# A two-layer transformer on one core: output turns of 36 columns, and grouped mask matmuls

## The edit

`turn_output` gives TensorE the identity's columns 0 to 8 of each group of 32 as the moving operand, 36 columns in place of all 128, in a plain matmul in place of a transpose; the turned tile is 36 columns wide in PSUM, and `normalise` reads it there. In `maxima`, a slot that holds the two narrow diagonal tiles (128 and 256 columns) forms both tiles' scores first, and then adds both masks with one group of four matmuls, whose moving operand is the triangle read twice and whose destination is two blocks of 128 columns. The second tile of the bank no longer carries the start flag. Slots with one diagonal tile keep their order.

```diff
+OW = HG * (DH + 1)
@@ maxima
-                                         K[r:r + MROW, keys_at(layer, c), n, 0:w], start=True, stop=(c < b))
-                    if c == b:
-                        for part_n in range(2):
-                            for j in (2 * pair, 2 * pair + 1):
-                                r, n = heads(g, j)
-                                last = pe.matmul(PS[:, S_BANKS + j, col + w - P:col + w], IDH[r:r + ROWS, part_n, :],
-                                                 CMH[r:r + ROWS, part_n, :], start=False, stop=(part_n == 1))
+                                         K[r:r + MROW, keys_at(layer, c), n, 0:w], start=(col == 0), stop=(c < b))
                     col += w
+                if c == b:
+
+                    two = len(steps)
+                    for part_n in range(2):
+                        for j in (2 * pair, 2 * pair + 1):
+                            r, n = heads(g, j)
+                            if two == 2:
+                                dst = PS[:, S_BANKS + j, :].rearrange("p (t n) -> p t n", t=2)[:, :, 0:P]
+                                src = CMH[r:r + ROWS, part_n, :].unsqueeze(1).broadcast_to([ROWS, 2, P])
+                            else:
+                                dst, src = PS[:, S_BANKS + j, col - P:col], CMH[r:r + ROWS, part_n, :]
+                            last = pe.matmul(dst, IDH[r:r + ROWS, part_n, :], src, start=False, stop=(part_n == 1))
                 last.then_inc(s_full, 1)
@@ turn_output
+                ones = IDF[:, :].rearrange("p (j c) -> p j c", j=HG)[:, :, 0:DH + 1]
                 for q in range(TPB):
-                    last = pe.transpose(PS[:, bank_of("out", u), q * P:(q + 1) * P], OT[:, q * P:(q + 1) * P], IDF[:, :])
+                    last = pe.matmul(PS[:, bank_of("out", u), q * OW:(q + 1) * OW], OT[:, q * P:(q + 1) * P], ones,
+                                     start=True, stop=True)
@@ normalise
-                o = bank(bank_of("out", u)).rearrange("p (q j c) -> p q j c", q=TPB, j=HG)
+                o = bank(bank_of("out", u))[:, 0:TPB * OW].rearrange("p (q j c) -> p q j c", q=TPB, j=HG)
```

## The program it belongs to

```python
x = x + _L0_attn_ref(_layernorm(x, axis=-1), L0_attn_w_qkv, L0_attn_w_o, L0_attn_log_scale)
x = x + _L0_ffn_ref(_layernorm(x, axis=-1), L0_ffn_w1, L0_ffn_b1, L0_ffn_w2, L0_ffn_b2)
x = x + _L1_attn_ref(_layernorm(x, axis=-1), L1_attn_W_q, L1_attn_W_k, L1_attn_W_v, L1_attn_W_o)
x = x + _L1_ffn_ref(_layernorm(x, axis=-1), L1_ffn_w_gate, L1_ffn_w_up, L1_ffn_w_down)
...
scores = jnp.einsum('bhqd,bhkd->bhqk', q, k) / math.sqrt(D_HEAD)
scores = jnp.where(causal[None, None], scores, -jnp.inf)
attn = jax.nn.softmax(scores, axis=-1)
out = jnp.einsum('bhqk,bhkd->bhqd', attn, v)
```

## The kernel as it stood

| what | value |
|---|---|
| time, median of 3 runs | 980.91 us |
| time of the profiled execution | 973.24 us |
| its span | 971.5 us |
| TensorE busy | 873.1 us (90%), 9317 matmuls |
| VectorE busy | 752.4 us (77%) |
| ScalarE busy | 711.3 us (73%) |
| GpSimd busy | 319.8 us (33%) |
| mean granted TensorE clock | 0.975 of full speed |
| mask matmuls (line 488) | 74.3 us, 1024 of them |
| output turns (line 552) | 21.3 us, 128 of them |

### One profiled run, no edit

The page is one execution under the profiler, slowest core; times in us unless marked ns, Lnnn a source line. Parts: engine busy times, 40 slices in busy tenths (PEclk is TensorE's granted clock), DMA queues, the critical chain, the costliest instruction groups (busy, mean ns, idle before and its releaser), DMA issues. The chain is left out here.

```text
span 971.5 us, 22985 instructions
## 1 busy us (share of the span) xinstructions
PE 873.1 (90%) x9317; PEld 348.1 (36%) x9317; DVE 752.4 (77%) x1027; ACT 711.3 (73%) x1372; POOL 319.8 (33%) x679
## 2 busy tenths in 40 slices
PE   2678899999989998999999999989999999999985
PEld 2444434333343332333333343333332332342332
DVE  5869777887867988788999978888999889970112
ACT  3547576877767877688888768876889768889851
POOL 7239733744615612164011236520110200120331
PEclk9779999998999999999999999999999999999997
DMA  4000000000000000000000000000000000000000
GB/s 114 1 2 2 2 2 2 2 2 1 2 3 1 2 2 2 2 2 2 2 3 2 3 2 2 2 1 13 3 2 2 2 12 3 2 4 2 1 8 16
DMA packets 8393, 5.67 MB, mean 6 GB/s; under 512 B 1376, under 2 KB 8160, under 8 KB 8288
## 3 DMA queue, kind: packets, MB, share of 16 engines
q1 hardware_dynamic: 7472, 4.13, 1.5%
q10 hardware_dynamic: 816, 0.08, 0.1%
HBM read 2.76 MB, written 1.05 MB: 4 GB/s over the span
## 5 line engine op out<-in xcount | busy, mean ns | idle before, releaser
L715 DVE TENSOR_REDUCE max_parts<-ps 128x2 f32<-128x1024 f32 (+3 forms) x640 | 650.4, 1057 | 109.3 <-PE ps L482 53.8
L927 ACT ACTIVATE exps<-ps 128x512 f32<-128x512 f32 (+1 forms) x1152 | 589.4, 575 | 108.2 <-PE ps L505 95.6
L534 PE MATMUL ps<-exps,v_all 128*9 128x256 f32 (+3 forms) x4352 | 336.9, 381 | 11.9 <-ACT out_turned L933 6.7
L505 PE MATMUL ps<-q_stacks,k_stacks 64*128 64x512 bf16 (+3 forms) x1280 | 255.6, 355 | 11.6 <-ACT exps L927 4.1
L482 PE MATMUL ps<-k_stacks,q_stacks 48*128 48x512 bf16 (+3 forms) x1280 | 242.7, 352 | 19.1 <-DVE max_parts L715 17.0
L505 PEld LDWEIGHTS ps<-q_stacks,k_stacks 64*128 64x128 bf16 x1280 | 72.4, 93 | 230.1 <-ACT exps L927 149.7
L1224 POOL TENSOR_SCALAR_AFFINE_SELECT exps<-exps 128x512 f32<-128x512 f32 x64 | 40.8, 638 | 256.8 <-ACT exps L927 256.7
L534 PEld LDWEIGHTS ps<-exps,v_all 128*9 128x9 f32 x4352 | 64.9, 88 | 167.2 <-issue 99.6
L482 PEld LDWEIGHTS ps<-k_stacks,q_stacks 48*128 48x128 bf16 x1280 | 65.9, 95 | 50.6 <-DVE max_parts L715 29.7
L1205 POOL CAST neg_max_bf<-neg_max 128x16 bf16<-128x16 f32 x32 | 7.1, 223 | 209.9 <-DVE neg_max L722 209.9
L488 PE MATMUL ps<-causal_halves,ident_halves 64*128 64x128 bf16 x1024 | 74.3, 221 | 0.0
(11 more groups left out here) (158 smaller groups left out, 680.4 us busy)
## 6 DMA issues: line engine op xcount, KB each, us to landing
q_stacks<-neg_max_rows SPq DMA_DIRECT2D x128, 3.0 KB
x_res<-in_L_attn_x SPq DMA_DIRECT2D x4, 256.0 KB, 5.2
out_x<-x_res SPq DMA_DIRECT2D x4, 256.0 KB, 2.3
w_t<-in_L_ffn_w SPq DMA_DIRECT2D x2, 256.0 KB, 5.7
w_qkv_sb<-in_L_attn_w_qkv SPq DMA_DIRECT2D x1, 192.0 KB, 4.6
w_gate_t<-in_L_ffn_w_gate SPq DMA_DIRECT2D x1, 192.0 KB, 5.1
w_up_t<-in_L_ffn_w_up SPq DMA_DIRECT2D x1, 192.0 KB, 5.1
w_down_t<-in_L_ffn_w_down SPq DMA_DIRECT2D x1, 192.0 KB, 5.0
```

Source lines behind the costliest of these rows:

```text
L505: last = pe.matmul(PS[:, bank_of("exp", 4 * e + j), col:col + BLK - q0], K[r:r + ROWS, keys_at(layer, kt // TPB), n, at:at + P], Q[r:r + R ...
L534: last = pe.matmul(PS[32 * j:32 * j + DH + 1, O_BANK, q0 + lo:q0 + hi], VX[:, layer, kt, HG * g + j, :], PR[:, (4 * e + j) % NPR, from_col ...
L715: last = dve.tensor_reduce(MX[:, c, q, 2 * pair:2 * pair + 2], PS[:, S_BANKS + 2 * pair:S_BANKS + 2 * pair + 2, col:col + w], AX.X, ALU.max)
L927: act.activation(PR[:, (4 * e + j) % NPR, 0:w], PS[:, bank_of("exp", 4 * e + j), 0:w], ACT.Exp, scale=SCALE)\
```

## A guess before measuring

TensorE was taken to bound the kernel. Masks were booked at 0 to 1 us and output turns at 6 us, of which some four fifths, 5 us, reach the end: 976.0 us from 980.91, range 970.5 to 980.5.

## Measured

The edit cost 0.96% of the run time.

The kernel became slower: 989.03 us (median of 4 runs, 987.85 to 991.51) against 979.72 us (median of 4 runs, 978.52 to 981.47), a ratio of 1.0096 with a 95% interval of 1.007 to 1.0122. The prediction was 976.0 us.

What follows compares the result with a forecast made beforehand.

Steps and rivals of the forecast that it cites:

- TensorE bounds the kernel: From 400 to 500 us TensorE is busy 96.97 of 100 us, against 88.11 for VectorE and 84.43 for ScalarE.
- the four fifths of the prediction: Share of the 6 us saved on TensorE in the output turns that was to reach the end: 5 us.
- the masks bring 0 to 1 us: Mask matmuls: four of 256 columns replace eight of 128, same columns; 0 to 1 us gained over 64 slot halves.
- The way named as the strongest to a slower kernel: Narrow score pairs adjacent, second pair's weight load exposed: 0.1 us for each of 64 slot halves, 6.4 us; 987 us.
- an output turn gets about 0.2 us shorter: Output turns, 36 columns instead of 128: about 0.2 us saved a turn, 6 us in all.
- its own two bounds, 3.8 and 11.2 us: Output turns' total saving: 3.8 us if weight loads set the pace, 11.2 us if only column time counts.
- 0.093 us for that pace: Output turn: spacing between starts of its four weight loads, from their 0.42 us span, giving 0.37 us a turn.

## Afterwards

### Why the prediction was wrong

**The main cause.** In these traces a plain fp32 matmul stands as two operations on TensorE, each with its own weight load, where an fp32 transpose stands as one. The change turned 128 transposes into 128 plain matmuls, and the trace shows 256 records in place of 128. A turn of four tiles holds TensorE for 1.01 us against 0.59 us, 13.4 us more over 32 turns. Making only the transpose a plain matmul, with all 128 columns kept, brought the time from 980.37 to 989.34 us, 9.0 us: nearly the measured loss of the change, 9.3 us (979.72 to 989.03 us). Doing each transpose twice, with no plain matmul in the turns, gave a turn of about the same length and 986.96 us against 979.11 us.

The Trainium skill says on the page "FP8 and Floating Point Precision", section "TensorE Precision Notes", that true fp32 takes four passes through the array. The trace shows two records for each call; whether each stands for two passes, no run here shows. The Trainium skill's page "TensorE: Matmul & The Clock Gate", section "Terms", calls the transpose mode four times faster for fp32. Here four plain matmuls of 128 columns, eight operations, held TensorE for 1.09 us and four transposes for 0.59 us; from start to start within a turn a plain matmul took 0.22 us and a transpose 0.11 us. That is about twice and not four times, and the measurement decides.

**"TensorE bounds the kernel" held; the share that reaches the end stays open.** Doubling work on TensorE alone moved the end. With doubled transposes, 7.85 of some 14 us more in the turns (0.44 us, times 32) reached it; with plain matmuls of 128 columns, 9.0 of 16 us (0.50 us); with the change, 9.3 of 13.4 us (0.42 us); with plain turns of 36 columns and the masks as before, 12.6 of the same 13.4 us. These shares go from 0.56 to 0.94, with the granted clock in them as well, so they neither bear out nor refute the four fifths of the prediction.

**That the masks bring 0 to 1 us held within what can be seen.** The mask part alone measured a ratio of 1.0006 (0.9977 to 1.0036), too wide to tell 0 from 1 us, and a half slot with two narrow tiles takes 0.48 us against 0.49. The same columns pass through the array. The way named as the strongest to a slower kernel, an uncovered weight load between the two short score pairs, did not happen: 0.17 us lie between the first scores and the masks, as much as the two score pairs took before (0.06 and 0.11 us).

**That an output turn gets about 0.2 us shorter is the step that failed.** The prediction scaled its four operations from 128 to 36 columns (0.14 us a turn), or held them at the pace of their loads (0.37 us), and in both cases counted four; it booked 6 us less on TensorE in 32 turns, where the middle of its own two bounds, 3.8 and 11.2 us, is 7.5 us. The turn became 0.42 us longer instead. There were eight operations, and they were not paid by columns: the eight loads span 0.97 us both with 36 columns and with 128. At 0.19 us for one load they start (0.97 - 0.19) / 7 = 0.11 us apart, the pace at which the transposes of 128 columns follow each other too. (The prediction read 0.093 us for that pace out of the span of four loads; in the turn that it read, they start 0.06, 0.11 and 0.11 us apart.) The whole turn differs by 0.08 us (1.01 against 1.09 us), and in the traces that lies between its first operation and its second, 0.13 against 0.21 us.

Whether it is the weight load or another cost of each operation that sets the pace of 0.11 us, the runs don't separate. The Trainium skill's page "TensorE: Matmul & The Clock Gate", section "LDWEIGHTS (loading the stationary operand)", has the load's time go by the columns of the stationary operand. These were 128 throughout, and with them the 0.97 us stayed when the moving columns changed, so far the trace agrees. But one load has 192 ns in the plain matmul and 140 ns in the transpose, both with 128 columns, so here the columns alone don't give its time.

**The trace before already showed it.** Two lines of the kernel before, a plain fp32 matmul (the output projection, 8 blocks of 4 tiles, so 32 calls) and the turn (32 turns of 4, so 128 calls), each as the view of one line gives it, with the durations of one record in ns (least, median, most):

```profile
L648 PEld LDWEIGHTS ps<-w_o_sb,att_t x64: 186/192/193, 122.7 to 948.7; 128*128 128x128 f32 x64
```

```profile
L552 PEld LDWEIGHTS ps<-ident_f,out_turned x128: 137/140/230, 88.0 to 945.5; 128*128 128x128 f32 x128
```

The plain matmul has 64 records for 32 calls and a load of 192 ns; the transpose has one record for each call and a load of 140 ns. After the change the turn has moved to the other kind, by both signs:

```profile
L560 PEld LDWEIGHTS ps<-ident_f,out_turned x256: 186/192/333, 87.4 to 962.8; 128*128 128x128 f32 x128
```

The prediction called the four transposes of a turn fp32 matmuls and did not ask whether a plain one costs the same. The mean duration of one record doesn't tell them apart (290 ns for the transpose, 287 for the plain matmul in the groups of TensorE). Dividing the counts by the calls of the program would have given the other sign: eight operations at the 0.11 us at which the four transposes follow each other are about 0.9 us, against 0.5.

### What to carry to other kernels

Count the records of a line against the calls of the program before scaling its cost: a plain fp32 matmul shows two for each call here, an fp32 transpose one. Don't scale a short fp32 matmul with a weight load of its own by its moving columns: 92 columns less were worth 0.08 us in eight operations here. And halving the number of mask matmuls, with equal columns through the array, brought nothing that the runs can see: 0.48 against 0.49 us.

### What was not expected of the hardware

TensorE's granted clock falls in this kernel to its lower level, 1.2 of 2.4 GHz, for some microseconds at changing places. The windows of the kernel after from 365 to 385 us (stretch, length, busy us and instructions of TensorE, its weight loads, VectorE, ScalarE and GpSimd, then granted clock, DMA share, GB/s):

```profile
365.00:370.00 5.00, 4.11 (x44) 0.94 (x36) 5.00 (x5) 0.94 (x2) 0.94 (x1) 1.00 0.01 2
370.00:375.00 5.00, 4.38 (x24) 1.85 (x23) 4.96 (x7) 3.91 (x9) 0.00 (x0) 0.75 0.01 3
375.00:380.00 5.00, 5.00 (x28) 0.62 (x27) 3.35 (x4) 2.92 (x6) 0.00 (x0) 0.57 0.00 0
380.00:385.00 5.00, 5.00 (x55) 1.45 (x52) 4.59 (x5) 4.42 (x9) 0.00 (x0) 1.00 0.00 0
```

An output turn runs at 371.75 us here, TensorE having had short waits for VectorE's maxima and ScalarE's exponentials (0.19 to 0.40 us each), and the matmuls behind it are stretched: eight product records of 512 columns take 1.89 us against 1.05 in the kernel before, whose profiled execution has no dip in this stage. It is tempting to hold the longer turns responsible. But the kernel with only the masks changed, whose turns are those of before, has the same dip at the same stage:

```profile
365.00:370.00 5.00, 4.46 (x19) 1.48 (x19) 4.71 (x7) 3.77 (x9) 0.00 (x0) 0.64 0.00 0
370.00:375.00 5.00, 5.00 (x32) 0.80 (x28) 4.11 (x4) 3.30 (x8) 0.00 (x0) 0.68 0.00 0
375.00:380.00 5.00, 5.00 (x54) 1.48 (x52) 4.59 (x5) 4.58 (x10) 0.00 (x0) 1.00 0.02 3
```

That execution took 979.57 us at a mean clock of 0.965, about the median of the kernel before. And two kernels were slower without a lower clock: the four runs with doubled transposes took 986.38 to 988.24 us at 0.969 to 0.972, and the four with plain matmuls of 128 columns 987.88 to 989.83 us at 0.969 to 0.971, where the kernel before had 0.955 to 0.970. So such a loss comes without a lower clock. The clock does go with the time of single executions: of 13 runs of the kernel before on one chip, the slowest took 987.2 us at the lowest clock, 0.955, and the fastest 973.9 us at the highest, 0.970.

What stays open: plain turns of 36 columns alone took 992.93 us, and of 128 columns 989.34 us, without overlap of their runs, although the narrow turn is 0.08 us shorter. The clock was lower in all four runs with narrow turns, 0.957 to 0.964 against 0.969 to 0.971. At the 13.3 us for 0.015 of those 13 runs, the difference of the two means, 0.009, would be some 8 us (an estimate), enough for the 3.6 us between them. That the narrow turns pull the clock down is argued and not shown, as the kernel before reached 0.955 too. Open as well is why the full change, with the same narrow turns, took 989.03 us and not 992.93, when the masks alone showed no gain.
